# Attention and ternary FFN on one core: totals in another bank, keys between scores, a reordered last attention step, an early one-column Gelu

## The chip, the cores and the metric

The kernel runs on one core of a Trainium2 chip. Its engines run side by side and meet through semaphores: TensorE (PE) multiplies matrices into PSUM, VectorE (DVE) and ScalarE (ACT) read PSUM and SBUF, GpSimd (POOL) works on SBUF, and SyncE (SP) issues DMAs. The metric is the device time of one execution in microseconds (us).

## What is computed

x has 8 groups of 512 tokens with 128 features, all fp32. The reference, cut to what matters:

```python
qkv = einsum('bsd,fd->bsf', layernorm(x), W) + b
q, k, v = split(qkv, 3)
attn = softmax(einsum('bik,bjk->bij', q, k) / 128, axis=1)   # over the queries
x = x + einsum('bij,bjk->bik', attn, v)

def ternary_linear(x, w):
    alpha = mean(abs(w))
    w_t = sign(w) * (abs(w) > 0.5 * alpha)
    return einsum('bsd,fd->bsf', x / (rms(x) + 1e-8), w_t)

h = gelu(ternary_linear(layernorm(x), w_up), approximate=False)   # 512 wide
x = x + ternary_linear(h, w_down)
```

## The kernel before

Steps s = 0 to 7 are the attention of the 8 groups, steps 8 to 15 (A_END to B_END) the FFN of the same groups. A group is four tiles of 128 tokens. Each engine has one program, written out by hand in a fixed order; an instruction that waits holds all that stands behind it on its engine. The helpers carry the step n or s and often the tile j as arguments, and the text writes them as exp(7,0).

fp32 values are split for TensorE into an fp16 head (made by ScalarE) and an fp16 remainder (made by VectorE or GpSimd), so that products run in fp16 passes. In an attention step:

- bn_stats and bn_aggr on VectorE (token_stats, combine_stats), two or three steps ahead. GpSimd turns them into -mean and 1/std (roots: two small operations and a power) and applies them (apply_norm, xn, L491). From step 8 on roots gives two square roots, and VectorE makes the reciprocal of their sum (norm_reciprocal, L752) before GpSimd may apply it.
- TensorE transposes xn into psT (L1001). ScalarE takes the head (x_head, L351), VectorE the remainder (x_rest, L688).
- project_keys multiplies by the joined key-query matrix (bank psO for groups 0 and 1, psT after that), kq_head and kq_rest split the result. There is one buffer kq_hi and one kq_lo.
- scores(s) fills four banks psS, one per tile of keys. VectorE takes the maximum of each (maximum, L712) and makes biases for two tiles at a time (exp_bias, L717). ScalarE computes exp (L363) with its row sums.
- project_values writes psV; v_head on ScalarE and v_rest on VectorE scale by the reciprocal sums and split. project_values(s) waits for v_rest(s - 1), whose input psV it overwrites.
- p_head (ScalarE) and p_rest (GpSimd, L495) split three of the four tiles of the probabilities. weigh_values(s - 1) waits for all of them, then multiplies them by the values in psO; add_attention adds the result to x on VectorE. Steps 0 and 7 weigh in fp32 without a split.

An FFN step: project_up into the four psS banks, gelu and h_head on ScalarE, h_rest on VectorE, then sum_squares (the diagonal of h h^T in psQ, taken by mean_square on VectorE, rooted by root_meansq on GpSimd), project_down, and add_ffn.

The thresholds of the ternary weights come once, at the start. ScalarE sums the absolute weights (wsum), and TensorE adds them over the partitions into psV[:, 0, 0:2], a bank that project_values(0) needs next, so TensorE waits there until VectorE has read it (thresholds, L694). GpSimd (compare_below) and VectorE (ternary) form the weights later: ternary(0) in step 7, ternary(1) in step 8.

TensorE's order at the start, which the change touches:

```python
transposes(1)
scores(0)
project_keys(1)
pe.wait_ge(wsum_ready, 1)
nc.tensor.matmul(psV[:, 0, 0:2], ones[:, :], wsum[:, :], start=True, stop=True).then_inc(wsum_total, 1)
pe.wait_ge(wv_split, 1)
pe.wait_ge(thresholds_ready, 1)
project_values(0)
```

Of the kernel before, what the change touches and what calls it, by code (L numbers as in the profile page):

```python
# [28 lines left out]
P = 128  # L29
# [21 lines left out]
def build(nc, x_d, w_d, bcol_d, wup_d, wdn_d, out_d):  # L51
# [14 lines left out]
    with ExitStack() as ctx:  # L66
# [52 lines left out]
        kq_hi = sb("kq_hi", [P, TOKENS], F16)  # L119
        kq_lo = sb("kq_lo", [P, TOKENS], F16)  # L120
# [17 lines left out]
        rrms = sb("rrms", [P, TILES])  # L138
        last_meansq = sb("last_meansq", [P, TILES])
# [164 lines left out]
        def _(act):  # L304
# [15 lines left out]
            def first_kq_head(h):  # L320
                act.wait_ge((k_half, k_done)[h], 1)
                nc.scalar.mul(kq_hi[:, halves[h]], first_k[h],
                              1.0 / (S_N * S_M)).then_inc((kqhi_half, kqhi_ready)[h], 1)
# [35 lines left out]
            def kq_head(n):  # L359
                act.wait_ge(k_done, n + 1)  # L360
                nc.scalar.mul(kq_hi[:, :], key_bank(n), 1.0 / (S_N * S_M)).then_inc(kqhi_ready, 1)
# [45 lines left out]
            x_head(1)  # L407
            exp(0, 0)
            kq_head(1)
            exp(0, 1)  # L410
            exp(0, 2)
            exp(0, 3)
            x_head(2)
            for s in range(1, A_END):
                if 0 < s < A_END - 1:
# [7 lines left out]
                    x_head(s + 2)  # L423
                    v_head(s)
                    p_head(s, 2)
                    continue
# [10 lines left out]
                else:  # L437
                    x_head(s + 2)
# [15 lines left out]
        def _(pool):  # L454
# [73 lines left out]
            for s in range(A_END):  # L528
                if s >= 1:
                    if s >= 2:  # L530
                        for j in range(P_SPLIT):
                            p_rest(s - 1, j)
                    if s + 2 < A_END:
                        roots(s + 2)
                    if pool_tiles(s + 2):
# [6 lines left out]
            for s in range(A_END + 1, B_END):  # L542
                if s + 2 < B_END:
                    apply_norm(s + 2)
                root_meansq(s - 1)
                if s + 3 < B_END:
# [7 lines left out]
        def _(dve):  # L554
# [80 lines left out]
            def first_kq_rest(h):  # L635
                dve.wait_ge((kqhi_half, kqhi_ready)[h], 1)
                nc.vector.scalar_tensor_tensor(out=kq_lo[:, halves[h]], in0=first_k[h], scalar=1.0 / (S_N * S_M),
                                               in1=kq_hi[:, halves[h]], op0=ALU.mult,
# [55 lines left out]
            def thresholds():  # L694
                dve.wait_ge(wsum_total, 1)
                nc.vector.tensor_scalar(scl[:, T_UP:T_DN + 1], psV[:, 0, 0:2], 0.5 / (F * D), None, ALU.mult)
                nc.vector.tensor_scalar(scl[:, NT_UP:NT_DN + 1], psV[:, 0, 0:2], -0.5 / (F * D), None,
# [8 lines left out]
            def kq_rest(n):  # L706
                dve.wait_ge(kqhi_ready, n + 1)
                nc.vector.scalar_tensor_tensor(out=kq_lo[:, :], in0=key_bank(n), scalar=1.0 / (S_N * S_M),
                                               in1=kq_hi[:, :], op0=ALU.mult,
# [143 lines left out]
            value_weight_rest()  # L853
            x_rest(1)
            maximum(0, 0)
            maximum(0, 1)
            exp_bias(0, 0)
            maximum(0, 2)
# [388 lines left out]
```

## Time and profile before

| what | value |
|---|---|
| median of 3 runs | 129.29 us |
| lowest and highest | 128.13, 129.8 us |
| the profiled execution | 128.41 us |
| its span in the trace | 126.6 us |
| mean granted TensorE clock | 0.996 of full speed |

The span runs from the first to the last instruction that the profiler saw. The page lists busy time per engine; the timeline lists instructions with their start, their length and, in brackets, how long the engine stood idle before and which instruction released it. Rows with x2 or x4 merge instructions that follow each other; the length is then that of all of them. Consecutive instructions of one engine overlap a little, so a start is more exact than an end. Times of TensorE's ends are modelled.

### The profile page before, as it was taken

To read this page: it belongs to the slowest core of one execution; us is meant where nothing else is said; L and a number is where in the kernel's file an instruction comes from. 1 tells how busy PE (TensorE), PEld (TensorE's weight loads), DVE (VectorE), ACT (ScalarE), POOL (GpSimd) and SP (SyncE) were. 2 spreads that over 40 slices of the span, in tenths; PEclk is the share of its full clock that TensorE was granted. 3 is DMA by queue.
4 is the path that set the end of the run, shared out by engine and by line. 5 is a ranking of instruction groups with operands and counts; after the bars stand their busy time and mean duration, and the time that the engine had idled before them with its cause. 6 is when DMAs were issued, how large, how long until landed. Compare 5 with 4: busy or idle time off the path is not lost.

```text
span 126.6 us, 3444 instructions
## 1 busy us (share of the span) xinstructions
PE 116.2 (92%) x1211; PEld 87.5 (69%) x1211; DVE 113.3 (89%) x427; ACT 91.9 (73%) x213; POOL 86.2 (68%) x145
## 2 busy tenths in 40 slices
PE   4898699999999999999986997999999999999990
PEld 1244367949587595875936882988787969697980
DVE  2899989889799997999979798899999999988993
ACT  4584575969969699796995699929495949587500
POOL 2286598568889797898988659645979788512340
PEclk9999999999999999999999999999999999999998
DMA  3893000000000000000000000000120202020204
GB/s 108 292 372 119 3 0 5 0 0 3 5 0 3 0 5 0 3 0 0 5 0 0 0 0 0 5 0 27 66 83 5 83 0 83 5 85 5 83 0 166
DMA packets 3184, 5.12 MB, mean 40 GB/s; under 512 B 480, under 2 KB 1120, under 8 KB 3168
## 3 DMA queue, kind: packets, MB, share of 16 engines
q1 hardware_dynamic: 2880, 4.79, 10.5%
q8 instruction: 9, 0.15, 0.5%
q10 hardware_dynamic: 288, 0.13, 0.5%
q14 instruction: 7, 0.06, 0.1%
HBM read 2.82 MB, written 2.10 MB: 39 GB/s over the span
## 4 chain that ended last, share of the span: by engine, by line
PE 28%; DVE 26%; ACT 16%; issue 13%; POOL 13%; DMA 3%; ACTq 0%; DVEq 0%; POOLq 0%
POOL xn L491 5%; ACT prob L370 5%; DVE psQ L714 5%; PE psO L1088 4%; PE psT L1001 3%; POOL rms L512 3%; DVE h_lo L765 3%; PE psS L1058 3%; PE psS L1057 3%; PE psS L1056 3%; DVE x L792 3%; DMA b_col<-in_b_cols 3%; ACT psS L389 2%; DVE xT_lo L690 2%; ACT h_hi L396 2%
## 5 line engine op out<-in xcount | busy, mean ns | idle before, releaser
L491 POOL TENSOR_SCALAR xn<-x,nmean,rstd 128x128 f32<-128x128 f32 x56 | 24.9, 458 | 7.2 <-DVE rstd L758 5.3
L370 ACT ACTIVATE prob<-psS,nbias,scl 128x512 f32<-128x512 f32 x32 | 24.6, 779 | 3.9 <-DVE nbias L719 3.8
L497 POOL TENSOR_TENSOR p_lo<-prob,p_hi 128x512 f16<-128x512 f32 x18 | 20.6, 1157 | 5.9 <-ACT p_hi L376 5.9
L765 DVE SCALAR_TENSOR_TENSOR h_lo<-h_hi,psS 128x512 f16<-128x512 f16 x32 | 20.6, 678 | 1.0 <-ACT h_hi L396 0.8
L714 DVE TENSOR_REDUCE psQ<-psS 128x1 f32<-128x512 f32 x32 | 21.0, 687 | 0.0
L389 ACT ACTIVATE psS<-psS 128x512 f32<-128x512 f32 x32 | 17.7, 598 | 1.2 <-PE psS L1103 1.2
L396 ACT ACTIVATE h_hi<-psS 128x512 f16<-128x512 f32 x32 | 17.7, 624 | 0.0
L512 POOL TENSOR_TENSOR rms<-meansq,p_half 128x4 f32<-128x4 f32 x7 | 7.0, 1007 | 10.1 <-DVE on_diag L776 10.1
L479 POOL TENSOR_TENSOR root<-mv,p_half 128x8 f32<-128x8 f32 x8 | 13.1, 1637 | 0.7
L1072 PE MATMUL psO<-v_hi,p_hi 128*128 128x128 f16 x72 | 13.3, 219 | 0.0
L1073 PE MATMUL psO<-v_lo,p_hi 128*128 128x128 f16 x72 | 13.3, 219 | 0.0
L1074 PE MATMUL psO<-v_hi,p_lo 128*128 128x128 f16 x72 | 13.3, 219 | 0.0
L1116 PE MATMUL psQ<-h_hi 128*128 128x128 f16 x112 | 13.3, 219 | 0.0
L1117 PE MATMUL psQ<-h_lo,h_hi 128*128 128x128 f16 x112 | 13.3, 219 | 0.0
L1102 PE MATMUL psS<-xT_hi,tern 128*128 128x512 f16 x32 | 12.2, 380 | 0.8 <-DVE h_lo L765 0.8
L659 DVE BATCH_NORM_STATS2 bn<-x 128x6 f32<-128x128 f32 x60 | 12.8, 278 | 0.0
L1056 PE MATMUL psS<-xT_hi,kq_hi 128*128 128x512 f16 x32 | 12.1, 379 | 0.0
L690 DVE SCALAR_TENSOR_TENSOR xT_lo<-psT,xT_hi 128x512 f16<-128x512 f32 x15 | 10.3, 686 | 2.1 <-ACT xT_hi L355 1.1
L1057 PE MATMUL psS<-xT_lo,kq_hi 128*128 128x512 f16 x32 | 12.1, 379 | 0.0
L1058 PE MATMUL psS<-xT_hi,kq_lo 128*128 128x512 f16 x32 | 12.1, 379 | 0.0
L1103 PE MATMUL psS<-xT_lo,tern 128*128 128x512 f16 x32 | 12.1, 379 | 0.0
L357 ACT ACTIVATE xT_hi<-psT 128x512 f16<-128x512 f32 x8 | 4.8, 601 | 9.5 <-PE psT L1001 9.5
(178 smaller groups left out, 351.1 us busy)
## 6 DMA issues: line engine op xcount, KB each, us to landing
x<-in_x SPq DMA_DIRECT2D x7, 256.0 KB, 5.3
out<-x SPq DMA_DIRECT2D x7, 256.0 KB, 2.1
ffn_w<-in_w_up_t SPq DMA_DIRECT2D x1, 256.0 KB, 4.1
ffn_w<-in_w_down_t SPq DMA_DIRECT2D x1, 256.0 KB, 4.8
out<-x SPq DMA_DIRECT2D x2, 128.0 KB, 1.7
w_nat<-in_w SPq DMA_DIRECT2D x1, 192.0 KB, 3.1
x<-in_x ACTq DMA_DIRECT2D x1, 128.0 KB, 3.0
x<-in_x SPq DMA_DIRECT2D x1, 128.0 KB, 2.8
```

The lines of the kernel that those rows point to most:

```text
L370: nc.scalar.activation(prob[:, s % 2, j, :], psS[j][:, :], ACT.Exp, bias=nbias[:, j:j + 1], scale=scl[:, EXP_SCALE:EXP_SCALE + 1], accum_o ...
L389: nc.scalar.activation(psS[c][:, :], psS[c][:, :], ACT.Gelu, scale=1.0 / S_N).then_inc(gelu_done, 1)
L396: nc.scalar.mul(h_hi[:, s % 2, c, :], psS[c][:, :], S_H).then_inc(hhi_ready, 1)
L491: last = nc.gpsimd.tensor_scalar(xn[:, n % 2, t * D:(t + 1) * D], x[:, n % GROUPS, t * D:(t + 1) * D], nmean[:, u, t:t + 1], rstd[:, u, t: ...
L497: nc.gpsimd.tensor_tensor(p_lo[:, s % 2, j, :], prob[:, s % 2, j, :], p_hi[:, s % 2, j, :], ALU.subtract).then_inc(plo_pool, 1)
L714: nc.vector.tensor_reduce(nmax[:, j:j + 1], psS[j][:, :], AX.X, ALU.max, negate=True).then_inc(max_done, 1)
L765: nc.vector.scalar_tensor_tensor(out=h_lo[:, s % 2, c, :], in0=h_hi[:, s % 2, c, :], scalar=-1.0 / S_H, in1=psS[c][:, :], op0=ALU.mult, op ...
L1056: nc.tensor.matmul(psS[j][:, :], hi, xT_hi[:, s % 2, :], start=True, stop=False)
L1057: nc.tensor.matmul(psS[j][:, :], hi, xT_lo[:, s % 2, :], start=False, stop=False)
L1058: nc.tensor.matmul(psS[j][:, :], lo, xT_hi[:, s % 2, :], start=False, stop=True).then_inc(scores_done, 1)
L1072: nc.tensor.matmul(psO[:, t, :], hi, v_hi[:, u, j, :], start=(j == 0), stop=False)
L1073: nc.tensor.matmul(psO[:, t, :], hi, v_lo[:, u, j, :], start=False, stop=False)
```

## The change

- **FFN totals.** The matmul of the weight sums goes to psQ[:, 0:2] and to a place before transposes(1); thresholds reads it there and moves on VectorE from behind exp_bias(0,1) to before x_rest(1). project_values(0) waits for it no more.
- **Group 1's keys.** kq_hi and kq_lo get two buffers. project_keys(1) stands between scores tiles 0, 1 and tiles 2, 3 of group 0; kq_head(1) stands before exp(0,0), kq_rest(1) before maximum(0,2), and x_head(2) before exp(0,2). VectorE's step 1 is written out: x_rest(2) goes into it before divide_values(0), its maxima follow without a v_rest.
- **Roots between low parts.** GpSimd runs roots(s + 2) before p_rest(s - 1, 2). weigh_values starts with two of the three low parts and takes the third one at the end of each tile, with a wait after tile 0.
- **Last attention step.** In step 6 x_head(8) moves behind v_head(6) and p_head(6,2). In step 7 VectorE runs the first bias before v_rest(6), and x_rest(8) and norm_reciprocal(9) behind the second bias.
- **Gelu table.** ScalarE runs a Gelu of one column after the exps of step 7, ahead of x_head(9).
- **FFN roots.** roots(12) and roots(13) run in step 9, roots(14) in step 10, roots(15) in step 12 as before; combine_stats(15) moves ahead of mean_square(11).

The diff, without the hunks that only index the second key buffer or declare the one-column tile:

```diff
--- before.py
+++ after.py
@@ -116,8 +116,8 @@
         xT_hi = sb("xT_hi", [P, 2, TOKENS], F16)
         xT_lo = sb("xT_lo", [P, 2, TOKENS], F16)
 
-        kq_hi = sb("kq_hi", [P, TOKENS], F16)
-        kq_lo = sb("kq_lo", [P, TOKENS], F16)
+        kq_hi = sb("kq_hi", [P, 2, TOKENS], F16)
+        kq_lo = sb("kq_lo", [P, 2, TOKENS], F16)
         nbias = sb("nbias", [P, TILES])
         prob = sb("prob", [P, 2, TILES, TOKENS])
         p_hi = sb("p_hi", [P, 2, P_SPLIT, TOKENS], F16)
...
@@ -358,7 +359,7 @@
 
             def kq_head(n):
                 act.wait_ge(k_done, n + 1)
-                nc.scalar.mul(kq_hi[:, :], key_bank(n), 1.0 / (S_N * S_M)).then_inc(kqhi_ready, 1)
+                nc.scalar.mul(kq_hi[:, n % 2, :], key_bank(n), 1.0 / (S_N * S_M)).then_inc(kqhi_ready, 1)
 
             def exp(s, j):
                 act.wait_ge(bias_ready, 2 * s + j // 2 + 1)
...
@@ -405,12 +406,12 @@
             first_kq_head(0)
             first_kq_head(1)
             x_head(1)
+            kq_head(1)
             exp(0, 0)
-            kq_head(1)
             exp(0, 1)
+            x_head(2)
             exp(0, 2)
             exp(0, 3)
-            x_head(2)
             for s in range(1, A_END):
                 if 0 < s < A_END - 1:
                     kq_head(s + 1)
...
@@ -420,9 +421,12 @@
                     exp(s, 2)
                     exp(s, 3)
                     p_head(s, 1)
-                    x_head(s + 2)
+                    if s < A_END - 2:
+                        x_head(s + 2)
                     v_head(s)
                     p_head(s, 2)
+                    if s == A_END - 2:
+                        x_head(s + 2)
                     continue
                 if s + 1 < A_END:
                     kq_head(s + 1)
...
@@ -435,6 +439,8 @@
                     v_head(s)
                     p_head(s, 2)
                 else:
+
+                    nc.scalar.activation(gelu_one[:, :], ones[:, 0:1], ACT.Gelu)
                     x_head(s + 2)
             for s in range(A_END, B_END):
                 if A_END + 1 < s < B_END - 1:
...
@@ -528,10 +534,12 @@
             for s in range(A_END):
                 if s >= 1:
                     if s >= 2:
-                        for j in range(P_SPLIT):
-                            p_rest(s - 1, j)
+                        p_rest(s - 1, 0)
+                        p_rest(s - 1, 1)
                     if s + 2 < A_END:
                         roots(s + 2)
+                    if s >= 2:
+                        p_rest(s - 1, 2)
                     if pool_tiles(s + 2):
                         apply_norm(s + 2)
                     if s + 3 >= A_END:
...
@@ -542,8 +550,12 @@
             for s in range(A_END + 1, B_END):
                 if s + 2 < B_END:
                     apply_norm(s + 2)
+                if s == A_END + 1:
+                    roots(s + 3)
                 root_meansq(s - 1)
-                if s + 3 < B_END:
+                if s == A_END + 1 or A_END + 1 < s < A_END + 3:
+                    roots(s + 4)
+                if s == A_END + 4:
                     roots(s + 3)
             for half in range(2):
                 pool.wait_ge(last_meansq_ready, half + 1)
...
@@ -693,8 +705,8 @@
 
             def thresholds():
                 dve.wait_ge(wsum_total, 1)
-                nc.vector.tensor_scalar(scl[:, T_UP:T_DN + 1], psV[:, 0, 0:2], 0.5 / (F * D), None, ALU.mult)
-                nc.vector.tensor_scalar(scl[:, NT_UP:NT_DN + 1], psV[:, 0, 0:2], -0.5 / (F * D), None,
+                nc.vector.tensor_scalar(scl[:, T_UP:T_DN + 1], psQ[:, 0:2], 0.5 / (F * D), None, ALU.mult)
+                nc.vector.tensor_scalar(scl[:, NT_UP:NT_DN + 1], psQ[:, 0:2], -0.5 / (F * D), None,
                                         ALU.mult).then_inc(thresholds_ready, 1)
 
             def ternary(m):
...
@@ -851,32 +863,38 @@
             first_kq_rest(0)
             first_kq_rest(1)
             value_weight_rest()
+            thresholds()
             x_rest(1)
             maximum(0, 0)
             maximum(0, 1)
             exp_bias(0, 0)
+            kq_rest(1)
             maximum(0, 2)
             maximum(0, 3)
             exp_bias(0, 1)
-            thresholds()
-            kq_rest(1)
             token_stats(3)
+            x_rest(2)
             combine_stats(3)
-
-            for s in range(1, A_END):
-                if 0 < s < A_END - 1:
+            divide_values(0)
+            maximum(1, 0)
+            maximum(1, 1)
+            exp_bias(1, 0)
+            maximum(1, 2)
+            maximum(1, 3)
+            exp_bias(1, 1)
+            kq_rest(2)
+            token_stats(4)
+            combine_stats(4)
+
+            for s in range(2, A_END):
+                if s < A_END - 1:
                     if s == A_END - 2:
                         norm_reciprocal(s + 2)
-                    if s == 1:
-                        divide_values(0)
-                    else:
-                        reciprocal_sums(s - 1)
-                    if s >= 2:
-                        add_attention(s - 2)
+                    reciprocal_sums(s - 1)
+                    add_attention(s - 2)
                     x_rest(s + 1)
                     maximum(s, 0)
-                    if s >= 2:
-                        v_rest(s - 1)
+                    v_rest(s - 1)
                     maximum(s, 1)
                     exp_bias(s, 0)
                     if s > 3:
...
@@ -894,39 +912,20 @@
                     if s <= 3:
                         combine_stats(s + 3)
                     continue
-                if s >= 2:
-                    add_attention(s - 2)
-                if s == 1:
-                    divide_values(0)
-                else:
-                    reciprocal_sums(s - 1)
-                x_rest(s + 1)
+                add_attention(s - 2)
+                reciprocal_sums(s - 1)
                 maximum(s, 0)
                 maximum(s, 1)
-                if s + 2 >= A_END:
-                    norm_reciprocal(s + 2)
-                if s >= 2:
-                    v_rest(s - 1)
                 exp_bias(s, 0)
+                v_rest(s - 1)
                 maximum(s, 2)
                 maximum(s, 3)
                 exp_bias(s, 1)
-                if s == A_END - 1:
-                    ternary(0)
-                if s > 3:
-                    combine_stats(s + 3)
-                if s + 2 == A_END - 1:
-                    apply_norm(s + 2)
-                elif s > 3:
-                    token_stats(s + 4)
-                else:
-                    token_stats(s + 3)
-                if s + 1 < A_END:
-                    kq_rest(s + 1)
-                if s <= 3:
-                    combine_stats(s + 3)
-                if s == 3 or s + 2 == A_END - 1:
-                    token_stats(s + 4)
+                x_rest(s + 1)
+                norm_reciprocal(s + 2)
+                ternary(0)
+                combine_stats(s + 3)
+                token_stats(s + 4)
             add_attention(A_END - 2)
             divide_values(A_END - 1)
             x_rest(A_END + 1)
...
@@ -957,13 +956,13 @@
                 if s + 2 < B_END:
                     norm_reciprocal(s + 2)
                 h_rest(s, 0)
+                if s == A_END + 4:
+                    combine_stats(A_END + 7)
                 mean_square(s - 1)
                 h_rest(s, 1)
                 h_rest(s, 2)
                 if s == A_END + 2:
                     combine_stats(A_END + 6)
-                if s == A_END + 4:
-                    combine_stats(A_END + 7)
                 h_rest(s, 3)
                 if s == A_END + 3:
                     token_stats(A_END + 7)
...
@@ -1039,20 +1038,20 @@
                     last = nc.tensor.matmul(psV[:, t, :], lo, wv_hi[:, :], start=False, stop=True)
                 last.then_inc(v_done, 1)
 
-            def scores(s):
+            def scores(s, tiles=range(TILES)):
                 if s >= 1:
                     pe.wait_ge(kqlo_ready, s + 1)
                 else:
                     pe.wait_ge(xlo_ready, 1)
                     pe.wait_ge(kqlo_half, 1)
-                for j in range(TILES):
+                for j in tiles:
                     if s == 0 and j == 2:
                         pe.wait_ge(kqlo_ready, 1)
                         pe.wait_ge(wv_split, 1)
                     if s >= 1:
                         pe.wait_ge(exp_done, 4 * (s - 1) + j + 1)
-                    hi = kq_hi[:, j * P:(j + 1) * P]
-                    lo = kq_lo[:, j * P:(j + 1) * P]
+                    hi = kq_hi[:, s % 2, j * P:(j + 1) * P]
+                    lo = kq_lo[:, s % 2, j * P:(j + 1) * P]
                     nc.tensor.matmul(psS[j][:, :], hi, xT_hi[:, s % 2, :], start=True, stop=False)
                     nc.tensor.matmul(psS[j][:, :], hi, xT_lo[:, s % 2, :], start=False, stop=False)
                     nc.tensor.matmul(psS[j][:, :], lo, xT_hi[:, s % 2, :], start=False,
...
@@ -1060,19 +1059,26 @@
 
             def weigh_values(s):
                 pe.wait_ge(vlo_ready, splits(s))
-                pe.wait_ge(plo_pool, P_SPLIT * splits(s))
+                pe.wait_ge(phi_ready, P_SPLIT * splits(s))
+                pe.wait_ge(plo_pool, P_SPLIT * splits(s) - 1)
                 pe.wait_ge(exp_done, TILES * (s + 1))
                 if s >= 1:
                     pe.wait_ge(x2_ready, s)
                 u = s % 2
                 for t in range(TILES):
+                    tok = slice(t * P, (t + 1) * P)
                     for j in range(P_SPLIT):
-                        hi = p_hi[:, u, j, t * P:(t + 1) * P]
-                        lo = p_lo[:, u, j, t * P:(t + 1) * P]
+                        hi = p_hi[:, u, j, tok]
                         nc.tensor.matmul(psO[:, t, :], hi, v_hi[:, u, j, :], start=(j == 0), stop=False)
                         nc.tensor.matmul(psO[:, t, :], hi, v_lo[:, u, j, :], start=False, stop=False)
-                        nc.tensor.matmul(psO[:, t, :], lo, v_hi[:, u, j, :], start=False, stop=False)
-                    last = nc.tensor.matmul(psO[:, t, :], prob[:, u, P_SPLIT, t * P:(t + 1) * P], v_s[:, u, P_SPLIT, :],
+                        if j < P_SPLIT - 1:
+                            nc.tensor.matmul(psO[:, t, :], p_lo[:, u, j, tok], v_hi[:, u, j, :], start=False, stop=False)
+                    nc.tensor.matmul(psO[:, t, :], prob[:, u, P_SPLIT, tok], v_s[:, u, P_SPLIT, :],
+                                     start=False, stop=False)
+                    if t == 0:
+
+                        pe.wait_ge(plo_pool, P_SPLIT * splits(s))
+                    last = nc.tensor.matmul(psO[:, t, :], p_lo[:, u, P_SPLIT - 1, tok], v_hi[:, u, P_SPLIT - 1, :],
                                             start=False, stop=True)
                 last.then_inc(pv_done, 1)
 
...
@@ -1174,13 +1180,12 @@
             pe.wait_ge(m_split, 1)
             first_keys(0)
             first_keys(1)
+            pe.wait_ge(wsum_ready, 1)
+            nc.tensor.matmul(psQ[:, 0:2], ones[:, :], wsum[:, :], start=True, stop=True).then_inc(wsum_total, 1)
             transposes(1)
-            scores(0)
+            scores(0, (0, 1))
             project_keys(1)
-            pe.wait_ge(wsum_ready, 1)
-            nc.tensor.matmul(psV[:, 0, 0:2], ones[:, :], wsum[:, :], start=True, stop=True).then_inc(wsum_total, 1)
-            pe.wait_ge(wv_split, 1)
-            pe.wait_ge(thresholds_ready, 1)
+            scores(0, (2, 3))
             project_values(0)
             transposes(2)
             for s in range(1, A_END):
```

## Rows read from the trace of the kernel before

**Rows 1.** Page, part 1: busy us, share of the span, instructions.

```profile
PE 116.2 (92%) x1211; PEld 87.5 (69%) x1211; DVE 113.3 (89%) x427; ACT 91.9 (73%) x213; POOL 86.2 (68%) x145
```

**Rows 2.** List of waits, whole span: waiting, releaser, us in total, times, longest.

```profile
PEld psV L1037 <- DVE v_lo L741: 2.7, 4, 2.0
...
PEld psT L1001 <- POOL xn L491: 1.5, 5, 0.4
```

**Rows 3.** Timeline, TensorE, start: start us, us, engine, line, operation, [idle before <-releaser].

```profile
15.90 0.22 PE L1037 MATMUL psV<-wv_hi,xT_hi 128*128 128x128 f16 x1 [1.03 <-DVE scl L697]
```

**Rows 4.** Timeline, VectorE and ScalarE, 12 to 29 us.

```profile
12.01 0.69 DVE L690 SCALAR_TENSOR_TENSOR xT_lo<-psT,xT_hi 128x512 f16<-128x512 f32 x1 [0.21 <-ACT xT_hi L355]
...
14.19 0.78 ACT L370 ACTIVATE prob<-psS,nbias,scl 128x512 f32<-128x512 f32 x1 [2.22 <-DVE nbias L719]
...
17.70 0.61 ACT L355 ACTIVATE xT_hi<-psT 128x512 f16<-128x512 f32 x1
...
20.94 0.77 ACT L370 ACTIVATE prob<-psS,nbias,scl 128x512 f32<-128x512 f32 x1
...
28.91 0.77 ACT L370 ACTIVATE prob<-psS,nbias,scl 128x512 f32<-128x512 f32 x1
```

**Rows 5.** Timeline, ScalarE and VectorE, one group of attention.

```profile
44.38 0.77 ACT L370 ACTIVATE prob<-psS,nbias,scl 128x512 f32<-128x512 f32 x1
...
48.43 0.62 ACT L355 ACTIVATE xT_hi<-psT 128x512 f16<-128x512 f32 x1
...
49.08 0.69 DVE L690 SCALAR_TENSOR_TENSOR xT_lo<-psT,xT_hi 128x512 f16<-128x512 f32 x1 [0.19 <-ACT xT_hi L355]
...
52.05 0.77 ACT L370 ACTIVATE prob<-psS,nbias,scl 128x512 f32<-128x512 f32 x1
```

**Rows 6.** Timeline, GpSimd, one group of attention.

```profile
42.86 1.15 POOL L497 TENSOR_TENSOR p_lo<-prob,p_hi 128x512 f16<-128x512 f32 x1 [0.72 <-ACT p_hi L376]
...
44.11 0.19 POOL L471 TENSOR_SCALAR nmean<-mv 128x4 f32<-128x4 f32 x1
...
45.84 1.74 POOL L491 TENSOR_SCALAR xn<-x,nmean,rstd 128x128 f32<-128x128 f32 x4 [0.18 <-POOL rstd L476]
```

**Rows 7.** Timeline, TensorE and VectorE, last attention step.

```profile
64.46 0.38 PE L1058 MATMUL psS<-xT_hi,kq_lo 128*128 128x512 f16 x1
...
66.77 0.85 DVE L741 SCALAR_TENSOR_TENSOR v_lo<-psV,rsums,v_hi 128x128 f16<-128x128 f32 x3
...
69.12 0.74 DVE L702 SCALAR_TENSOR_TENSOR tern<-ffn_w,scl,t_lt 128x512 f16<-128x512 f32 x1
```

**Rows 8.** Timeline, ScalarE, seam from attention to FFN.

```profile
67.78 0.78 ACT L370 ACTIVATE prob<-psS,nbias,scl 128x512 f32<-128x512 f32 x1 [1.59 <-DVE nbias L719]
...
72.11 0.60 ACT L357 ACTIVATE xT_hi<-psT 128x512 f16<-128x512 f32 x1 [1.18 <-PE psT L1001]
...
72.73 1.28 ACT L389 ACT_TABLE_LOAD   x1
...
74.02 1.56 ACT L389 ACTIVATE psS<-psS 128x512 f32<-128x512 f32 x3
```

**Rows 9.** Timeline, GpSimd, seam.

```profile
70.25 0.19 POOL L471 TENSOR_SCALAR nmean<-mv 128x4 f32<-128x4 f32 x1 [1.10 <-DVE mv L672]
...
70.79 1.64 POOL L479 TENSOR_TENSOR root<-mv,p_half 128x8 f32<-128x8 f32 x1
...
74.30 2.26 POOL L491 TENSOR_SCALAR xn<-x,nmean,rstd 128x128 f32<-128x128 f32 x4 [1.88 <-DVE rstd L758]
```

**Rows 10.** Instructions of line 491: count, ns min/median/max, first and last start.

```profile
L491 POOL TENSOR_SCALAR xn<-x,nmean,rstd x56: 441/447/971, 6.8 to 107.8; 128x128 f32<-128x128 f32 x56
```

**Rows 11.** Timeline, VectorE, first remainders of the FFN.

```profile
76.12 1.29 DVE L765 SCALAR_TENSOR_TENSOR h_lo<-h_hi,psS 128x512 f16<-128x512 f16 x2 [0.30 <-ACT h_hi L396]
```

**Rows 12.** Timeline, GpSimd and VectorE, roots(13) and norm_reciprocal(13).

```profile
92.30 1.64 POOL L479 TENSOR_TENSOR root<-mv,p_half 128x8 f32<-128x8 f32 x1
...
93.15 0.68 DVE L690 SCALAR_TENSOR_TENSOR xT_lo<-psT,xT_hi 128x512 f16<-128x512 f32 x1
...
93.97 0.16 DVE L755 TENSOR_REDUCE den<-root 128x4 f32<-128x8 f32 x1
```

More of the change, by code:

```diff
@@ L138, in build @@
         rrms = sb("rrms", [P, TILES])
+        gelu_one = sb("gelu_one", [P, 1])
         last_meansq = sb("last_meansq", [P, TILES])
@@ L321, in first_kq_head @@
                 act.wait_ge((k_half, k_done)[h], 1)
-                nc.scalar.mul(kq_hi[:, halves[h]], first_k[h],
+                nc.scalar.mul(kq_hi[:, 0, halves[h]], first_k[h],
                               1.0 / (S_N * S_M)).then_inc((kqhi_half, kqhi_ready)[h], 1)
@@ L636, in first_kq_rest @@
                 dve.wait_ge((kqhi_half, kqhi_ready)[h], 1)
-                nc.vector.scalar_tensor_tensor(out=kq_lo[:, halves[h]], in0=first_k[h], scalar=1.0 / (S_N * S_M),
-                                               in1=kq_hi[:, halves[h]], op0=ALU.mult,
+                nc.vector.scalar_tensor_tensor(out=kq_lo[:, 0, halves[h]], in0=first_k[h], scalar=1.0 / (S_N * S_M),
+                                               in1=kq_hi[:, 0, halves[h]], op0=ALU.mult,
                                                op1=ALU.subtract).then_inc((kqlo_half, kqlo_ready)[h], 1)
@@ L707, in kq_rest @@
                 dve.wait_ge(kqhi_ready, n + 1)
-                nc.vector.scalar_tensor_tensor(out=kq_lo[:, :], in0=key_bank(n), scalar=1.0 / (S_N * S_M),
-                                               in1=kq_hi[:, :], op0=ALU.mult,
+                nc.vector.scalar_tensor_tensor(out=kq_lo[:, n % 2, :], in0=key_bank(n), scalar=1.0 / (S_N * S_M),
+                                               in1=kq_hi[:, n % 2, :], op0=ALU.mult,
                                                op1=ALU.subtract).then_inc(kqlo_ready, 1)
```

## The prediction, made before the changed kernel ran

> **What bounds the kernel.** I read the page's busy line first [rows 1]: TensorE is busy 92% of the span, VectorE 89%, ScalarE 73%, GpSimd 68%. No engine leaves much room, so the end is set by work handed round between them. The list of waits comes next [rows 2]; it shows where TensorE stands still: 2.7 us of weight loads held by the value remainders v_lo, 1.5 us held by the normalised tokens xn. The timelines place such waits. At the start, values(0) waits 1.03 us for the thresholds [rows 3]. In the middle a loop of ScalarE and VectorE sets the pace [rows 5]: exp(4,0) starts at 44.38, ScalarE reaches x_head(6) at 48.43 (4.05 later, without a wait), x_rest(6) starts at 49.08 (0.65 later), and exp(5,0) at 52.05 (2.97 after that, time for x_rest, two maxima, v_rest and the bias). That is 7.67 us for a group. At the seam from attention to FFN three things queue: exp(7,0) waits 1.59 us for a bias that stands behind v_rest(6) on VectorE [rows 7, 8], a table load of 1.28 us stands in front of the first Gelu [rows 8], and h_rest(8,0) waits for what that Gelu feeds [rows 11].
>
> **FFN totals in psQ and group 1's keys between scores.** The totals' matmul moves to about 10.5 us, into the wait for xn(1); the two threshold operations move into the 0.21 us in which VectorE waits for xT_hi(1) [rows 4]. Both cost nothing. The wait of 1.03 us goes. TensorE's work of this stretch keeps its length, so I follow it: scores(0) tiles 0 and 1 to 12.65, keys(1) when x_rest(1) is done (12.01 + 0.69 = 12.70, start 12.8), keys end 13.45, scores tiles 2 and 3 to 14.75, values(0) to 15.4 and transposes(2) to 16.0, 1.1 us earlier than now. The next thing that is late is ScalarE: its new order puts x_head(2) ahead of exp(0,2), so this starts at 16.55 (16.05 and 0.5 for x_head), exp(0,3) at 17.30, and ScalarE is through at 18.05, where now it was so far at 17.70 [rows 4]. kq_head(1) costs nothing, for it fits ahead of exp(0,0), which waits 2.22 us for its bias, until 14.19 [rows 4]. VectorE: divide_values(0) after exp(0,3) ends at 19.1, two maxima and a bias later it is 20.6, so exp(1,0) starts at 20.6 instead of 20.94. ScalarE runs straight on from there: 4.05 us for exps and p_heads, so x_head(3) at 24.66, by when transposes(3) are done (24.5). Half a loop on, 0.65 + 2.97 us as in [rows 5], exp(2,0) could start at 28.28 instead of 28.91 [rows 4], or at 28.25 where its bias is the only wait. **Gain 0.66.**
>
> **POOL's roots between low parts.** In steps 2 to 5 GpSimd computes p_lo(1), waits 0.72 us for p_hi(2), then p_lo(2), then roots, then xn [rows 6]. With roots (44.11 to 45.84, 1.73 us less a start gap, so 1.6) in the wait, xn is done some 0.8 us sooner and p_lo(2) about 0.8 us later. The first covers TensorE's waits for xn (five, 1.5 us on the weight queue [rows 2]), but x_head is then held by ScalarE's own order, so a group's pace can only fall to the loop's own. Now it is (52.05 - 28.91) / 3 = 7.71 us [rows 4, 5]; I take 7.65, since the kq_head ahead of exp(5,0) may hold it 0.02. weigh_values starts without p_lo(2) and wants it 0.7 us later: by my sum 0.1 us too late in steps 2 to 4, covered by about 0.35 us that TensorE is ahead of the loop. Three groups at 0.06 give **0.17**, so exp(6,0) comes 0.83 us sooner.
>
> **New last attention step.** Times here are those of the trace, without the 0.83. v_head(6) goes ahead of x_head(8), and v_rest(6) no longer stands ahead of the bias: the last matmul of scores(7)'s tile 1 starts at 64.46 and is done at 64.84 [rows 7], maximum (0.69) and bias (0.22) follow, so bias(7,0) is done at 65.8, and exp(7,0) starts at 66.05, when x_head(8) is through, instead of 67.78 [rows 8]. v_rest(6) follows at 65.71 instead of 66.77 [rows 7], so values(7) and weigh_values(6) come 1.05 us sooner and could let transposes(9) start at 70.43. But norm_reciprocal(9) has moved from before v_rest(6) to after x_rest(8): it ends at 68.9 instead of before 66.8. GpSimd is behind it with apply_norm(9), then roots(10). apply_norm takes 1.74 us [rows 6] and in one group 2.26 us [rows 9], the one that ran beside ternary(1); the longest of its 56 pieces took 971 ns where the median is 447 [rows 10]. Now ternary(0) (0.74 us [rows 7]) starts at 68.8, just before apply_norm(9) at 69.08, so I take 2.26: xn(9) at 71.34, transposes(9) at 71.40. x_head(9) then starts at 72.03 against 72.11 [rows 8]: nearly all of the 1.05 us is lost. With 1.74 it would be 71.5.
>
> The Trainium skill's page SBUF — State Buffer, in its section Who interferes with whom, says that a VectorE instruction with two inputs in SBUF and a GpSimd one that reads SBUF exclude each other. The ternary is such an instruction (ffn_w and t_lt). By that rule 2.26 is the right value; without it the sum's gain would be 0.5 us larger.
>
> **Gelu table.** exp(7,3) leaves ScalarE at 69.53, the load of 1.28 us [rows 8] ends at 70.8, the one-column Gelu at about 71.0 (bounds: 0 and the 0.60 us of a full ACTIVATE [rows 8]; I take 0.2, since it has one column). Hidden work: ScalarE would wait until 72.03 for transposes(9), so 1 us of cover is left, and either bound fits; were the cover gone, 1.5 us would stand ahead of x_head(9). Gelu(8,0) starts at 72.53 instead of 74.02 [rows 8], 1.49 sooner, and h_hi(8,0) is there at 74.6. VectorE is next late. x_rest(9) starts at 72.66, norm_reciprocal(10) must wait for roots(10), which now end at 73.6 (they started at 70.25 before and at 71.4 now, and last 0.54 + 1.64 = 2.2 [rows 9]), and then combine, ternary(1) and stats follow, so h_rest(8,0) starts at 75.6 instead of 76.12 [rows 11], 0.50 sooner. Now VectorE waits between its four parts for ScalarE, 0.2 us, which goes, so transposes(10), behind the last of them, start 0.76 sooner. VectorE then waits 0.5 us for roots(11), but mean_square(8) waits for TensorE's sum_squares(8), so it is TensorE's **0.76** that counts there.
>
> The page ScalarE: Activation LUTs of the Trainium skill, section What ACT_TABLE_LOAD costs, gives both about 1.28 us and about 2.7 us with the drain. The trace has 1.28, from the end of x_head(9) to the start of the Gelu 1.31. By 2.7 the seam would give some 0.3 us less.
>
> **FFN's roots.** root(13) was ready only at 93.94 (92.30 + 1.64), and norm_reciprocal(13) started at 93.97 [rows 12], where x_rest(12), from 93.15 and 0.6 long, would have let it start at 93.75. With roots(13) a step earlier the wait goes: **0.20**. roots(12) ahead of root_meansq(8) cost nothing: rmsd(8) is done at 84.6 and VectorE wants it at 85.5. roots(15) keep their place behind root_meansq(11), so that wait stays. combine_stats(15) only moves within VectorE's row. From there TensorE has no waits of weight to the end.
>
> **Sum.** 0.66 + 0.17 + 0.76 + 0.20 = 1.8 us. The profiled execution took 128.41 us (span 126.6 and 1.8 around it), so 126.6 by its own time. It is 0.9 us below the median of 129.29; the four executions average 128.9, which gives 127.1. Midway, rounded: 126.9.
>
> **Rivals.** (a) Forecast, 126.9: chance 0.45. (b) ternary(0) does not stretch apply_norm(9): transposes(9) at 70.9, roots(10) 0.5 sooner, and 2.3 to 2.5 us in all, 126.3. For it: only one of 14 groups shows the stretch, and ternary(0) may land otherwise. Chance 0.25. (c) The start pays less: exp(0,2) behind x_head(2) keeps exp(1,0) at 20.94, and its 0.66 shrinks to 0.2, with the seam as in (a): 127.4. For it: exp(0,3) ends later than now by my own sum. Chance 0.18. (d) VectorE's waits at roots(10) and (11) do not show, and the seam gives the full 1.9 us by which Gelu(8,0) could come sooner: 3 us, 125.7. Against it: GpSimd is handed rstd(9) 2 us later. Chance 0.07. (e) The other side, slower: p_lo(2) comes late. It stands behind 1.6 us of roots, and weigh_values holds all of TensorE's later work. From 0.8 us more than my sum has (0.35 of cover, and 1.8 / 4 = 0.45 in each of four steps) the whole gain is gone. If both roots and p_lo were stretched by 0.52 as the xn group was, p_lo(2) is 1.04 later, less 0.35 is 0.7, four times is 2.8: 129.7. Against it: the p_lo shown took 1.15 us [rows 6] while VectorE was at work too. Chance 0.05. That none of the parts does anything, because the order is forced elsewhere, is left out: the 1.03 us wait is tied to one semaphore that is dropped.
>
> **The numbers.** 2% of 129.29 is 2.6 us, about what a measurement of this kernel tells from no change. Below 126.7 lie (d), most of (b) and a share of (a) by the spread of the runs (128.13 to 129.8): 0.36. Above 131.9 lies nothing but a far (e): 0.04. The rest, 0.60, is within 2%. The range runs from (d) on the profiled execution's base, 125.3, to (c) with 1.0 us on the median's, 128.3.
>
> **What the profile after would show.** The start is right if values(0) has no wait for scl and exp(1,0) starts near 20.6, exp(2,0) near 28.25. The loop is right if exp starts in steps 3 to 5 lie 7.65 us apart and TensorE's waits for xn are gone; a wait for p_lo at the new point would mean (e). The seam is right if exp(7,0) starts 1.7 us sooner relative to exp(6,0), if apply_norm(9) lasts 2.26 us and x_head(9) waits for it, if the table load lies wholly in ScalarE's wait, and if VectorE waits for roots(10) and (11). norm_reciprocal(13) should show no wait. A wrong place would most likely be the seam, where a later reciprocal on VectorE feeds three GpSimd steps in a row.

## The result and the profile after

| what | before | after |
|---|---|---|
| median, 20 runs each | 128.69 us | 127.47 us |
| profiled execution | 128.41 us | 127.41 us |
| its span | 126.6 us | 125.6 us |

The ratio after to before is 0.9909 with a 95% interval of 0.9892 to 0.9926: 0.9% faster. The forecast was 1.8 us of gain; the spans differ by 1.0 us, the medians by 1.2. In some executions the mean granted clock was 0.981 to 0.987 instead of 0.99 or more and the time 0.7 to 2.0 us longer; the first series of e5 below has four of them in 12, the kernel before beside it one in 23, and without them that series' ratio is 0.999 instead of 1.001.

The page of the kernel after, parts 1 and 4, answers to [rows 1]:

```profile
PE 116.3 (93%) x1211; PEld 86.7 (69%) x1211; DVE 114.2 (91%) x427; ACT 92.9 (74%) x214; POOL 86.7 (69%) x145
...
DVE 33%; POOL 17%; ACT 15%; PE 15%; issue 13%; DMA 3%; SPq 1%; DVEq 0%; POOLq 0%
```

TensorE's busy time is the same, but VectorE's has grown by 0.9 us (113.3 to 114.2) for the same 427 instructions. That is the first hint: the change only moves VectorE's work, so some instruction must have become longer. The chain of work that ended last now runs through VectorE for 33% of the span, where before it was 26%.

The start and the attention loop went by the forecast. Timeline of the kernel after, ScalarE; the first row of exp in each of steps 1, 2 and 5 answers to [rows 4, 5]:

```profile
20.54 0.78 ACT L371 ACTIVATE prob<-psS,nbias,scl 128x512 f32<-128x512 f32 x1 [0.27 <-DVE nbias L731]
...
28.21 0.78 ACT L371 ACTIVATE prob<-psS,nbias,scl 128x512 f32<-128x512 f32 x1
...
51.20 0.78 ACT L371 ACTIVATE prob<-psS,nbias,scl 128x512 f32<-128x512 f32 x1 [0.22 <-DVE nbias L731]
```

exp(1,0) was forecast for 20.6, exp(2,0) for 28.25. From exp(2,0) to exp(5,0) a step takes (51.20 - 28.21) / 3 = 7.66 us. At exp(5,0) the kernel is 0.85 us ahead of before (52.05). Then it loses all of it within one step. Timeline of after, VectorE and GpSimd, step 5, and TensorE's next transposes:

```profile
52.35 1.70 POOL L485 TENSOR_TENSOR root<-mv,p_half 128x8 f32<-128x8 f32 x1
...
53.41 2.04 DVE L696 TENSOR_SCALAR xn<-x,nmean,rstd 128x128 f32<-128x128 f32 x4
...
53.95 1.16 POOL L503 TENSOR_TENSOR p_lo<-prob,p_hi 128x512 f16<-128x512 f32 x1
...
55.50 0.66 PE L1000 MATMUL psT<-ident,xn 128*128 128x128 f32 x4 [1.15 <-DVE xn L696]
...
60.08 0.78 ACT L371 ACTIVATE prob<-psS,nbias,scl 128x512 f32<-128x512 f32 x1
```

Group 7 is one that VectorE normalises itself. This apply_norm(7), four tensor_scalar operations, takes 2.04 us. The same line of the two kernels, instruction by instruction (ns min/median/max):

```profile
L684 DVE TENSOR_SCALAR xn<-x,nmean,rstd x8: 334/340/342, 6.8 to 55.0; 128x128 f32<-128x128 f32 x8
```

```profile
L696 DVE TENSOR_SCALAR xn<-x,nmean,rstd x8: 333/338/1272, 6.8 to 55.1; 128x128 f32<-128x128 f32 x8
```

Before (the first fence) all eight take 0.34 us; after, one takes 1.27. It is the third of the four:

```profile
53.91 1.27 DVE L696 TENSOR_SCALAR xn<-x,nmean,rstd 128x128 f32<-128x128 f32 x1
```

It lies where GpSimd runs p_rest(5,0), 53.95 to 55.11. TensorE waits 1.15 us for it. VectorE's own row shows no idle time from there to the bias of exp(6,0), so the loss goes on whole: exp(6,0) starts at 60.08, where before it started at 59.98.

The seam answers to [rows 8, 9, 11]. Timeline of after, ScalarE, GpSimd and VectorE:

```profile
66.15 0.82 ACT L371 ACTIVATE prob<-psS,nbias,scl 128x512 f32<-128x512 f32 x1
...
69.22 2.08 POOL L497 TENSOR_SCALAR xn<-x,nmean,rstd 128x128 f32<-128x128 f32 x4 [2.19 <-DVE rstd L770]
...
69.84 1.28 ACT L443 ACT_TABLE_LOAD   x1
71.14 0.20 ACT L443 ACTIVATE gelu_one<-ones 128x1 f32<-128x1 f32 x1
72.05 0.60 ACT L358 ACTIVATE xT_hi<-psT 128x512 f16<-128x512 f32 x1 [0.71 <-PE psT L1000]
...
73.60 0.16 DVE L767 TENSOR_REDUCE den<-root 128x4 f32<-128x8 f32 x1 [0.23 <-POOL root L485]
...
75.59 2.46 DVE L777 SCALAR_TENSOR_TENSOR h_lo<-h_hi,psS 128x512 f16<-128x512 f16 x4
...
79.33 0.16 DVE L767 TENSOR_REDUCE den<-root 128x4 f32<-128x8 f32 x1 [0.49 <-POOL root L485]
```

The load lies wholly in ScalarE's wait, with 0.71 us to spare. apply_norm(9) is stretched to 2.08 us beside ternary(0), and VectorE waits for roots(10) and (11), as forecast.

For [rows 12], VectorE at group 13 in the kernel after; norm_reciprocal(13) starts 0.59 us behind x_rest(12), where before it was 0.82:

```profile
92.31 0.68 DVE L702 SCALAR_TENSOR_TENSOR xT_lo<-psT,xT_hi 128x512 f16<-128x512 f32 x1
92.90 0.15 DVE L767 TENSOR_REDUCE den<-root 128x4 f32<-128x8 f32 x1
```

### The profile page after: what moved, and what is told of

Same layout as the page of the kernel before. It is cut to its first block, busy times and chain, and to the rows that moved or that the text cites. A ratio compares the mean times of both kernels' runs of the same rounds, so it can differ in the third digit from the quotient of the medians.

```text
span 125.6 us, 3445 instructions
## 1 busy us (share of the span) xinstructions
PE 116.3 (93%) x1211; PEld 86.7 (69%) x1211; DVE 114.2 (91%) x427; ACT 92.9 (74%) x214; POOL 86.7 (69%) x145
## 4 chain that ended last, share of the span: by engine, by line
DVE 33%; POOL 17%; ACT 15%; PE 15%; issue 13%; DMA 3%; SPq 1%; DVEq 0%; POOLq 0%
ACT prob L371 11%; DVE psQ L726 8%; POOL xn L497 8%; POOL root L485 4%; DVE h_lo L777 3%; POOL rms L518 3%; DVE v_lo L753 3%; DMA x<-in_x 3%; DVE x L804 3%; ACT xT_hi L356 2%; DVE bn L671 2%; PE psT L1000 2%; DVE xT_lo L702 2%; DVE xn L696 2%; ACT p_hi L377 2%
## 5 line engine op out<-in xcount | busy, mean ns | idle before, releaser
L497 POOL TENSOR_SCALAR xn<-x,nmean,rstd 128x128 f32<-128x128 f32 x56 | 25.5, 469 | 8.5 <-DVE rstd L770 7.9
L1123 PEld LDWEIGHTS psQ<-h_lo,h_hi 128*128 128x128 f16 x112 | 11.0, 98 | 0.7
L1122 PEld LDWEIGHTS psQ<-h_hi 128*128 128x128 f16 x112 | 11.0, 98 | 0.7
```

Source lines behind the costliest of these rows:

```text
L497: last = nc.gpsimd.tensor_scalar(xn[:, n % 2, t * D:(t + 1) * D], x[:, n % GROUPS, t * D:(t + 1) * D], nmean[:, u, t:t + 1], rstd[:, u, t: ...
L1122: nc.tensor.matmul(out, hi, hi, start=(c == 0), stop=False)
L1123: last = nc.tensor.matmul(out, hi, lo, start=False, stop=(c == FC - 1))
```

## The experiments

What lies ahead of the first exp does not take the same time in every execution: exp(0,0) started between 14.17 and 15.37 us in the profiled ones. So spans are compared less that start. The table has all runs; "to exp(6,0)" counts from exp(0,0), "rest" from exp(6,0) to the end of the span. The span is known to 0.1 us only, so differences of less than 0.1 us in "span less start" and in "rest" say nothing; "to exp(6,0)" is good to 0.01.

| kernel | ratio to before, interval | span less start | to exp(6,0) | rest |
|---|---|---|---|---|
| before | 1 | 112.41 | 45.79 | 66.62 |
| after | 0.991 (0.989 to 0.993) | 111.43 | 45.91 | 65.52 |
| e1 old order in step 5 | 0.983 (0.979 to 0.987) | 110.54 | 44.98 | 65.56 |
| e2 low part waits | 0.987 (0.983 to 0.991) | 110.38 | 44.96 | 65.42 |
| e3 roots' order only | 1.007 (1.003 to 1.010) | 113.20 | 46.55 | 66.65 |
| e4 seam only | 0.993 (0.990 to 0.997) | 111.23 | 45.79 | 65.44 |
| e11 the same again | 0.991 (0.988 to 0.995) | 111.39 | 45.81 | 65.58 |
| e5 start only | 1.001 (0.998 to 1.005) | 111.87 | 45.18 | 66.69 |
| e10 the same again | 0.993 (0.990 to 0.997) | 111.85 | 45.18 | 66.67 |
| e6 e1, early reciprocal | 0.980 (0.976 to 0.984) | 109.75 | 44.99 | 64.76 |
| e7 e1, no early Gelu | 0.994 (0.990 to 0.997) | 111.31 | 44.98 | 66.33 |
| e8 old low-part order | 0.987 (0.983 to 0.991) | 110.58 | 45.13 | 65.45 |
| e9 e6, ternary(1) moved | 0.977 (0.973 to 0.982) | 109.86 | 45.00 | 64.86 |

### Is it p_lo that holds VectorE in step 5?

Theory A: p_rest(5,0) on GpSimd and apply_norm(7) on VectorE exclude each other. Theory B: something else of that stretch, the power of roots(8) first, stretches it. Two edits take p_rest(5,0) out from beside apply_norm(7) and leave the power of roots(8) beside it. e1 gives step 5 its old order:

```diff
+                    if s == A_END - 3:
+                        p_rest(s - 1, 2)
                     if s + 2 < A_END:
                         roots(s + 2)
-                    if s >= 2:
+                    if s >= 2 and s != A_END - 3:
                         p_rest(s - 1, 2)
```

> The kernel after, with GpSimd's old order in step 5 alone (p_rest(4,2) ahead of roots(7)). Theory A: the 0.93 us that the start had gained are lost at apply_norm(7) on VectorE, which lasts 2.04 us in the trace of after and 1.11 before, because p_rest(5,0) now starts at 53.95, inside it, and the two exclude each other. Then the old order puts p_rest(5,0) at 54.8, behind it: apply_norm(7) 1.1 us, exp(6,0) at 59.15 instead of 60.08, span 125.6 - 0.9 = 124.7. Theory B: what stretches apply_norm(7) is the power operation of roots(8) that runs beside it, or TensorE's or VectorE's load there; then it stays at 2.0 us and the span at 125.6.

e2 keeps the order and adds a wait:

```diff
                     if s >= 2:
+                        if s == A_END - 2:
+                            pool.wait_ge(xn_dve, 3)
                         p_rest(s - 1, 0)
```

> The kernel after, with one wait more and no other order: p_rest(5,0) on GpSimd waits until VectorE has written xn(7). Theory A (p_lo and VectorE's xn exclude each other): p_rest(5,0) starts at 54.6 instead of 53.95, apply_norm(7) takes 1.1 us, span 124.7. Theory B (roots(8) or the load of that stretch): roots(8) still run beside apply_norm(7), which stays at 2.0 us, and the wait can only cost: span 125.6 or more.

Timeline of e1, GpSimd and VectorE, step 5:

```profile
53.34 1.64 POOL L485 TENSOR_TENSOR root<-mv,p_half 128x8 f32<-128x8 f32 x1
53.50 1.11 DVE L698 TENSOR_SCALAR xn<-x,nmean,rstd 128x128 f32<-128x128 f32 x4
54.94 2.28 POOL L503 TENSOR_TENSOR p_lo<-prob,p_hi 128x512 f16<-128x512 f32 x2
```

And of e2:

```profile
52.67 1.71 POOL L485 TENSOR_TENSOR root<-mv,p_half 128x8 f32<-128x8 f32 x1
53.74 1.10 DVE L698 TENSOR_SCALAR xn<-x,nmean,rstd 128x128 f32<-128x128 f32 x4
54.92 2.28 POOL L503 TENSOR_TENSOR p_lo<-prob,p_hi 128x512 f16<-128x512 f32 x2 [0.55 <-DVE xn L698]
```

In both the power runs beside apply_norm(7) and apply_norm(7) takes 1.1 us; in e2 even the order is that of after. So it is p_rest(5,0) that holds VectorE, and B falls; how it does so no trace shows. The spans are 124.8 and 124.9 us (forecast 124.7), and up to exp(6,0) both take 0.93 to 0.95 us less than after. The series of times agree for e1 (0.983 against 0.991). For e2, a wait that only delays work, they show about half of it: 0.987 against 0.991, and the two intervals overlap a little.

e3 makes the collision where there was none, in the kernel before with nothing but the new order and the split wait of weigh_values.

> The kernel before with GpSimd's new order (roots between the low parts) and the split wait of weigh_values, nothing else. Theory A: p_rest(5,0) starts near 54.8, inside apply_norm(7), which ran from 54.24 to 55.35; it loses 0.6 to 0.9 us there, and with 0.1 us gained at the waits for xn the span is 127.1 to 127.4. Theory B: the new order is worth its 0.17 us and the loss needs the other edits: span 126.4.

Timeline of e3, VectorE and GpSimd, step 5:

```profile
54.79 2.02 DVE L686 TENSOR_SCALAR xn<-x,nmean,rstd 128x128 f32<-128x128 f32 x4
...
55.32 1.15 POOL L497 TENSOR_TENSOR p_lo<-prob,p_hi 128x512 f16<-128x512 f32 x1
```

It collides, and exp(6,0) comes 0.76 us later after exp(0,0), with nothing gained or lost behind it. The span of 128.1 lies above the expected range, because exp(0,0) started 0.7 us late in that run; less the start the loss is 0.8, as expected.

### What each part is worth

e4 has the last attention step, the Gelu and the FFN's roots alone; e5 has the totals and group 1's keys alone. Both are the hunks of the change for their part and nothing else.

> The kernel before with the new last attention step, the one-column Gelu and the FFN's roots, nothing else. Both theories, if the parts add as the prediction has them: 0.76 + 0.20 us gained, span 125.6, the same as the kernel after. A rival for the whole result, that the seam gave less and the start kept part of its gain, would have 126.0 or more.

> The kernel before with the totals in psQ and group 1's keys between the scores, nothing else; GpSimd keeps its old order. The runs' spans are compared less the start of exp(0,0), since the load phase ahead of it differs by up to 1 us between runs (before 126.6 - 14.2 = 112.4). Theory A (the start's gain is real and was lost at apply_norm(7) by the new GpSimd order alone): apply_norm(7) takes 1.1 us, the gain of 0.66 us lasts to the end, 111.6 to 111.8. Theory C: the start's gain is lost in the attention loop anyway, whatever GpSimd does: 112.4.

e4's rest is 65.44 us against 66.62 before: 1.2 us gained, behind exp(6,0) only. Its span of 126.6 is nevertheless the rival's, since exp(0,0) started at 15.37. e5 gains 0.61 us up to exp(6,0) and nothing after it; its 111.87 is just above the 111.6 to 111.8 expected. But e5's times showed no gain, and e4's exp(0,0) was over 1 us late, so both ran again.

> The same kernel as e5_start_only, whose trace showed a gain of 0.54 us behind exp(0,0) and whose times showed none (ratio 1.001). If the gain of the trace is real and the times were covered by the load phase's scatter, the ratio is 0.995 to 0.997 and the span less the start of exp(0,0) again 111.8 to 111.9. If the edits lengthen what lies ahead of exp(0,0), the start of exp(0,0) is again later than 14.2 by as much as the gain, and the ratio is 1.00.

> The same kernel as e4_seam_only (ratio 0.993; exp(0,0) at 15.37, over 1 us later than in the other runs). If that late start was scatter of the loads and not of the kernel, exp(0,0) starts between 14.2 and 14.9 here, the span less its start is again 111.2 and the ratio 0.990 to 0.993.

The stretches behind exp(0,0) repeat to 0.1 us or better for the start (111.87, 111.85) and to 0.2 for the seam (111.23, 111.39). The ratio of the start's kernel was 1.001 once and 0.993 once; the trace says 0.996 (0.55 of 128.7), which lies below the first interval and in the second. So the start's gain is shown in two traces and in one of two series of times. Of the distance in the first, 0.002 is the granted clock, as said with the result; the remainder stays open.

The late starts of exp(0,0) have two causes, and the traces tell them apart. One is the load of x. VectorE, e3 and then e10, at its second group of statistics; in the kernel before it does not wait there:

```profile
6.29 0.87 DVE L661 BATCH_NORM_STATS2 bn<-x 128x6 f32<-128x128 f32 x4 [0.74 <-DMA x<-in_x]
```

```profile
6.00 0.87 DVE L659 BATCH_NORM_STATS2 bn<-x 128x6 f32<-128x128 f32 x4 [0.50 <-DMA x<-in_x]
```

Their exp(0,0) starts 0.71 and 0.46 us late. The start's edits are not the reason: e3 has none of them, and after, e1, e7 and e8, which have them all, start at 14.17 to 14.26.

The other is TensorE's clock, in e4. Its loads land as before (VectorE's first wait for x ends at 3.55 us, before at 3.53, and no engine waits for a load from 5 us on). But the matmuls with which the kernel fills TensorE's time at the start (psS<-big) take longer. Timeline of before, then of e4, TensorE:

```profile
6.05 0.81 PE L989 MATMUL psS<-big 128*128 128x512 f16 x3
...
8.28 1.03 PE L989 MATMUL psS<-big 128*128 128x512 f16 x4
```

```profile
6.05 1.49 PE L992 MATMUL psS<-big 128*128 128x512 f16 x3
...
9.68 1.74 PE L992 MATMUL psS<-big 128*128 128x512 f16 x4
```

Until 10.5 us they start 0.43 us apart in e4. Before does so only up to 4.7 us; from 6.0 us on they start 0.21 us apart. 512 columns in 0.43 us are 1.2 GHz, in 0.21 us 2.4 GHz: TensorE's lower and its upper level. In all the other traces the upper level is reached by 7.8 us. e11, the same kernel, has it at 5.9 us and starts exp(0,0) at 14.31. So e4's late start is neither the loads nor the edit; why the clock rose later in this one execution stays open. The profile's granted clock for these microseconds reads 1.00 in both, so it shows only in the rows.

e8 takes the low-part order out of the kernel after.

> The kernel after with the old GpSimd order and the old single wait of weigh_values in all steps. The prediction gives the new order 0.17 us in steps 2 to 4; Theory A adds that it costs 0.93 in step 5. Then undoing it wholly gives a span less start of 110.7, 0.15 to 0.2 above e1_step5_old_order. If the order is worth nothing in the loop it gives 110.5, the same; if it is worth the 0.9 us of waits for xn, 111.4.

Up to exp(6,0) it takes 45.13 us, e1 takes 44.98: the order of steps 2 to 4 is worth 0.15 us, where 0.17 was forecast. In the whole span the two differ by no more than the 0.1 us to which it is known, so it cannot tell the expected 110.7 from 110.5. In the change as a whole the order was a loss: 45.91 with it, 45.13 without.

e7 is e1 less the one line of the Gelu of one column.

> e1_step5_old_order without the one-column Gelu, so that the table load of 1.28 us stands behind x_head(9) again. If the prediction's account of the seam holds (VectorE, not ScalarE, is next late), most of the 1.28 us is covered by VectorE's own work and 0.4 to 0.5 us are lost: span less start 110.9 to 111.0. Rival: the whole load stands on the path, 111.8.

The rest grows by 0.8 us (65.56 to 66.33), and the span less start, 111.31, lies between what the two theories had. The series of times differ by more, 127.87 against 126.48 us in the median. Timeline of e7, ScalarE and VectorE:

```profile
71.75 1.28 ACT L390 ACT_TABLE_LOAD   x1
...
75.14 1.28 DVE L778 SCALAR_TENSOR_TENSOR h_lo<-h_hi,psS 128x512 f16<-128x512 f16 x2 [0.39 <-ACT h_hi L397]
...
76.63 1.29 DVE L778 SCALAR_TENSOR_TENSOR h_lo<-h_hi,psS 128x512 f16<-128x512 f16 x2 [0.20 <-ACT h_hi L397]
```

VectorE waits for ScalarE twice, 0.59 us in all; in the kernel after its four remainders run as one block without a wait.

### A version that beats both

e6 is e1 with one more edit:

```diff
                 v_rest(s - 1)
+                norm_reciprocal(s + 2)
                 maximum(s, 2)
                 maximum(s, 3)
                 exp_bias(s, 1)
                 x_rest(s + 1)
-                norm_reciprocal(s + 2)
```

> e1_step5_old_order (span less the start of exp(0,0): 110.5) with norm_reciprocal(9) back ahead of VectorE's third maximum of step 7. Theory A says that two ops which both read SBUF twice or fast exclude each other across VectorE and GpSimd: apply_norm(9) then runs at 66 to 68 us, ahead of ternary(0), and takes 1.75 us instead of 2.1; transposes(9) start 0.7 us sooner, the waits of VectorE for roots(10) and (11) shrink by half, span less start 109.7. Rival: the seam is held by weigh_values(6) and VectorE's own row, not by GpSimd; then 110.4 to 110.6.

Timeline of e6, GpSimd and VectorE:

```profile
66.52 1.75 POOL L497 TENSOR_SCALAR xn<-x,nmean,rstd 128x128 f32<-128x128 f32 x4
...
68.29 0.74 DVE L716 SCALAR_TENSOR_TENSOR tern<-ffn_w,scl,t_lt 128x512 f16<-128x512 f32 x1
...
72.74 2.27 POOL L497 TENSOR_SCALAR xn<-x,nmean,rstd 128x128 f32<-128x128 f32 x4 [1.14 <-DVE rstd L772]
72.75 0.72 DVE L716 SCALAR_TENSOR_TENSOR tern<-ffn_w,scl,t_lt 128x512 f16<-128x512 f32 x1
```

apply_norm(9) is through when ternary(0) starts, and takes 1.75 us. The rest is 64.76, 0.8 us less than in e1. e6 makes apply_norm(9) both earlier and shorter, and at most 0.33 us (2.08 to 1.75) can be the shortening. The median is 125.72 us, ratio 0.980.

e9 moves ternary(1) on VectorE from behind combine_stats(11) to ahead of x_rest(9).

> e6_early_reciprocal (span less the start of exp(0,0): 109.75) with ternary(1) moved on VectorE from behind combine_stats(11) to ahead of x_rest(9), into a wait of 0.4 us. The exclusion theory: apply_norm(10), 2.27 us beside ternary(1) so far, takes 1.75 us, since its stretch goes with its neighbour; VectorE gains the 0.3 to 0.4 us of its wait: 109.4. Rival: the 2.27 us belong to group 10 itself or to another neighbour (bn_stats, bn_aggr) and stay.

The stretch at apply_norm(10) goes with its neighbour. Line of xn on GpSimd in e9 (in e6 its maximum is 975 ns):

```profile
L497 POOL TENSOR_SCALAR xn<-x,nmean,rstd x56: 447/452/496, 6.6 to 105.5; 128x128 f32<-128x128 f32 x56
```

But the wait that was to be filled was gone in e6 already (x_rest(9) follows at once), so rstd(10) came 0.66 us later, root(11) 0.14 later, and VectorE's wait there grew from 0.49 to 0.64. No time was gained: 109.86 against 109.75. The ratios, 0.977 and 0.980, have intervals that overlap. Both kernels beat the one before by 2% and the one after by about 1%.

## Why the prediction was right or wrong

**The time** was within the range, 0.57 us above the forecast of 126.9. The gain was 1.0 us of span where 1.8 was summed. The range, 125.3 to 128.3 (its lower end, 3 us off 128.41, should read 125.4), is wider than the mistake below, so the time alone would not have shown it. The number measured, 127.47, is that of rival (c), 127.4; that is luck, for (c) has exp(1,0) stay at 20.94, and it started at 20.54.

**Start, 0.66.** Right. exp(1,0) came at 20.54 (20.6), exp(2,0) at 28.21 (28.25), and values(0) had no wait. Alone it gave 0.61 up to exp(6,0).

**Low parts, 0.17.** Right for steps 2 to 4 (0.15), wrong for the change: the step that failed is the sentence that what the order gives reaches exp(6,0), "so exp(6,0) comes 0.83 us sooner". It followed ScalarE's row and TensorE's waits, and looked for a late p_lo(2). TensorE's waits for GpSimd's xn did go, and none for p_lo came. It did not ask what p_rest(5,0), now earlier, would run beside. What it ran beside was apply_norm(7) on VectorE: 0.93 us, more than the order and the start together had given. Rival (e), the slower one, had the right edit and the wrong victim: it feared for p_lo, which took no more than 1.17 us in any of the traces. It was VectorE's instruction that waited.

The prediction had the rule in hand, and a stretched instruction in its own rows [rows 9, 10]. It asked after such a pair for ternary(0) alone, as an operation with two inputs in SBUF, and not for GpSimd's p_lo and VectorE's xn. The Trainium skill's page SBUF — State Buffer, section Who interferes with whom, also lists tensor_scalar among the VectorE instructions that can take the pair of ports it shares with GpSimd. The trace agrees that it can be held: the longest xn of VectorE is 1272 ns in the kernel after, beside p_lo, and 342 ns in the kernel before. Whether that is by the ports no run here shows.

**Last attention step and Gelu, 0.76.** Right in its steps, a little small. transposes(10) started 18.47 us behind exp(6,0) (78.55 - 60.08), before it was 19.41: 0.94. Of this 0.63 is h_rest(8,0), forecast with 0.50, and 0.31 are VectorE's waits between its four parts, taken as 0.2 (these two terms add up to 0.70 in the prediction, not to the 0.76 it gives). apply_norm(9) took 2.08 instead of 2.26 us, since it started when ternary(0) had already run for 0.27 us. By e7 the Gelu's line alone is worth 0.8 us, more than the 0.4 to 0.5 expected there; without it VectorE's two waits for ScalarE are back, 0.59 us. norm_reciprocal(9) behind x_rest(8) was a cost inside this part: e6 undid it and won 0.8 us.

**FFN's roots, 0.20.** Right. norm_reciprocal(13) starts 0.23 us closer behind x_rest(12) than before. The rest of after is 1.10 us shorter than before, 0.94 of them by transposes(10), which leaves 0.16.

**Sum.** 0.61 + 0.15 + 1.10 - 0.93 = 0.93, against 0.98 measured (112.41 - 111.43). The last two of these are read from the trace of after itself. So the prediction's four terms came out nearly as forecast, and one is missing from its sum.

## What to carry to other kernels

When an edit moves work on one engine, look up on the other engines what will then run beside it, also where no semaphore links the two. Here GpSimd's 128x512 subtraction and VectorE's tensor_scalar were such a pair, and so were VectorE's ternary and GpSimd's tensor_scalar. The sign of it in a profile is an engine whose busy time grows at the same instruction count, and one instruction of a line at several times the median. Where two such instructions meet on the path, a wait that keeps them apart can be cheaper than the meeting, as in e2. And a profiled execution whose start is late should have its first microseconds read before the edit is blamed for it.

## What the runs showed of the hardware

- One 128x512 subtraction on GpSimd (1.16 us) held one 128x128 fp32 tensor_scalar of VectorE for 0.93 us (1272 ns instead of 340) in two kernels (after; in e3 1255 ns), and in none of those in which the two did not overlap. GpSimd's own instruction kept its 1.16 us, though VectorE's row starts first by 0.02 to 0.03 us.
- The power of 128x8 elements on GpSimd (1.64 to 1.71 us) ran beside the same tensor_scalar operations in e1 and e2 (in e2 beside the first three of the four) and held none of them up.
- The other way round, a ternary on VectorE (0.72 us) held one xn piece of GpSimd for 0.52 us (974 ns instead of 452), and was not longer itself for it (0.74 us in e9, apart from xn). After it was moved, the longest piece was 496 ns.
- With the load of x landing earlier or later the first exp started at 14.17 to 14.90 us, a scatter larger than what most edits here are worth; the stretch behind it repeated to 0.2 us or better.
- TensorE reached the upper level of its clock by 7.8 us in 12 of the 13 traces and only at about 11 us in one (e4), where the first exp then started at 15.37 us. The same kernel had it at 5.9 us in e11.
